# A fused graph block on eight cores: the first of four inputs loaded in two 64-row halves, one on each load queue

## The chip, the cores and the metric

The program runs on all 8 NeuronCores of one Trainium2 chip. Each core handles 4 of the 32 graphs (inputs numbered 0 to 3 here) and exchanges nothing with the others. Time is device time in microseconds of the slowest core. A core has TensorE (PE in the profile), VectorE (DVE), ScalarE (ACT), GpSimd (POOL) and SyncE (SP). SyncE and ScalarE each issue loads from their own instruction queue, and all loads of a core share its 16 DMA engines.

## What is computed

Per graph, `x` is 256 x 128 and `adj` is 256 x 256, all fp32. The reference, cut to what matters:

```
h = relu(layernorm(x));  x = x + gnn(h)          # conv1, 17-tap conv2, message passing, gates
h = relu(layernorm(x));  x = x + attention(h, adj)

gnn:  c = relu(bn1(conv1(h)));  x_conv = relu(bn2(conv17(c)) + h)
      s = h @ w_se.T + b_se;  A = exp(-|s_i - s_j|^2);  x_nmp = A @ relu(h @ w_msg.T + b_msg)
      a GRU cell on [x_conv, x_nmp] with state h   # w_ih, w_hh: the "gate" weights
attention:  Xp = h @ W_a;  S = Xp Xp^T / norms;  softmax over edges of leaky(S);  elu(att @ h + bias)
```

## The kernel before

Each engine has one hand-written instruction order, and the engines are joined by semaphores only. An input of 256 x 128 lies in SBUF as 128 rows of two tiles, so a row of the load is 1024 bytes and one input is 128 KB. Every constant, weight and input is loaded once at the start, and the four outputs are stored at the end.

**Loads.** SyncE issues, in this order: `x_in[0]` (L357), `fronts` (L358: the batch-norm vectors and the conv1 and message weights), four pieces of the 17 conv taps (L359 to L362, into `raw`), inputs 2 and 3 in one load (L363), `adjT[0]` (L364), the gate weights `g_w` (L365, 576 KB), `adjT[1]`, `a_w`, two `adj_in`, `att_b`. ScalarE issues `x_in[1]` (L565) and `bias_rows` (L566) ahead of its own work.

**First work on VectorE.** Its order is `stats1(0)`, `aggregates1(0)`, `stats1(1)`, `aggregates1(1)`, `norm_vars` (needs `fronts`), `bias_high` (needs `bias_rows`), `xn1_(0)`, `bias_low`, `xn1_(1)`. `stats1(b)` waits for input b (L675, statistics at L677), `aggregates1` is L683. GpSimd makes `rstd1` from the mean and variance (L381, L384). `xn1_(0)` (L689) waits for that rstd, but stands on VectorE behind everything that input 1, `fronts` and `bias_rows` are needed for.

**TensorE.** It starts with 11 warm-up products on a constant tile (L1092), then transposes `xn1[0]` (`hT_(0)`, L1099), runs conv1 and the messages of graphs 0 and 1 (L1105, L1112, L1115), the conv products of the pair (L1146), and reaches `dist(0)` (L1131), for which ScalarE writes `dl` and `dr` (L495).

**ScalarE.** After its two load issues and `dist_pads` (L486) it copies `hT` (L224), makes the conv inputs, then in order: `gate_rounded(2)` (L221 on `g_w`, waits for the gate weights), `h_rounded(1)`, `gate_rounded(0)`, `dist_operands(0)` (L495). So `dist(0)` on TensorE stands behind the landing of `g_w` by way of ScalarE's order.

Of the kernel before, what the change touches and what calls it, by code (L numbers as in the profile page):

```python
# [7 lines left out]
P = 128  # L8
# [16 lines left out]
X_GROUPS = ((0,), (1,), (2, 3))  # L25
# [39 lines left out]
def build(nc, x0, x1_in, x23, adj, adj_t, front, bias, w_a, att_in, w_taps0, w_taps1, w_taps2, w_taps3, w_gates, out):  # L65
# [6 lines left out]
    with ctx:  # L72
# [9 lines left out]
        def sem(name):  # L82
            return ctx.enter_context(nc.semaphore(name))

        def sems(name, count):
            return [sem(f"{name}{i}") for i in range(count)]
# [26 lines left out]
        x_in = [x_all[:, b, :, :] for b in range(B_CORE)]  # L113
# [49 lines left out]
        x_loaded, stored = sems("x_loaded", len(X_GROUPS)), sem("stored")  # L163
# [187 lines left out]
        @block.sync  # L351
        def _(sp):
            def store(b):
                sp.wait_ge(y_done[b], NT)
                sp.dma_start(out[b], y_out[b][:, :, :]).then_inc(stored, 16)

            sp.dma_start(x_in[0], x0).then_inc(x_loaded[0], 16)  # L357
            sp.dma_start(fronts[:, :], front).then_inc(front_loaded, 16)  # L358
            sp.dma_start(c2_w[:, LOADS[0][0]:LOADS[0][1], :], w_taps0).then_inc(taps_loaded[0], 16)  # L359
            sp.dma_start(c2_w[:, LOADS[1][0]:LOADS[1][1], :], w_taps1).then_inc(taps_loaded[1], 16)  # L360
            sp.dma_start(c2_w[:, LOADS[2][0]:LOADS[2][1], :], w_taps2).then_inc(taps_loaded[2], 16)
            sp.dma_start(c2_w[:, LOADS[3][0]:LOADS[3][1], :], w_taps3).then_inc(taps_loaded[3], 16)  # L362
            sp.dma_start(x_all[:, 2:4, :, :], x23).then_inc(x_loaded[2], 16)  # L363
            sp.dma_start(adjT[0][:, :, :], adj_t[0]).then_inc(adjT_loaded[0], 16)  # L364
            sp.dma_start(g_w[:, :, :], w_gates).then_inc(gate_loaded, 16)  # L365
            sp.dma_start(adjT[1][:, :, :], adj_t[1]).then_inc(adjT_loaded[1], 16)
            sp.dma_start(a_w[:, :], w_a).then_inc(a_loaded, 16)
            sp.dma_start(adj_in[0][:, :, :], adj[0]).then_inc(adj_loaded[0], 16)
            sp.dma_start(adj_in[1][:, :, :], adj[1]).then_inc(adj_loaded[1], 16)
            sp.dma_start(att_b[:, :], att_in.broadcast_to([P, D])).then_inc(att_loaded, 16)  # L370
            for b in range(B_CORE):
                store(b)
            sp.wait_ge(stored, 16 * B_CORE)
# [94 lines left out]
        def _(act):  # L468
# [90 lines left out]
            def v_pos_(b, t):  # L559
# [2 lines left out]
                act.activation(y_out[b][:, t, :], bank[:, BANK_PV[NT * b + t], 0:D], ACT.Relu,  # L562
                               scale=rinv[b][:, t:t + 1]).then_inc(v_pos_done, 1)

            act.dma_start(x_in[1], x1_in).then_inc(x_loaded[1], 16)  # L565
            act.dma_start(bias_rows[:, :], bias).then_inc(bias_loaded, 16)  # L566
            dist_pads()
# [104 lines left out]
        @block.vector  # L672
        def _(dve):
            def stats1(b):
                dve.wait_ge(x_loaded[min(b, len(X_GROUPS) - 1)], 16)  # L675
                for t in range(NT):
                    last = dve.bn_stats(stat1[b][:, t, :], x_in[b][:, t, :])  # L677
                last.then_inc(stat1_done, 1)
# [225 lines left out]

            dve.memset(bias_ones[:, :].bitcast(fp32), 1.0).then_inc(ones_made, 1)  # L905
            stats1(0)
            aggregates1(0)
            stats1(1)
            aggregates1(1)
            norm_vars()  # L910
# [16 lines left out]
            emb_(1)  # L927
            d_lo(dve, 0)
            stats1(2)
            emb_high(0)  # L930
            tap_sums(2)
# [634 lines left out]
```

## Time and profile before

| | before |
|---|---|
| median of 3 runs | 74.28 us (73.46 to 74.32) |
| the profiled execution's own time | 73.74 us |
| span of its slowest core (core 3) | 71.8 us; the eight cores 70.9 to 71.8 |
| PE busy on that core | 65.2 us (91%) |
| DVE / ACT / POOL busy | 58.8 / 45.8 / 15.5 us |
| DMA | 5.24 MB, nearly all of it in the first 20 us |

The span runs from a core's first to its last instruction; the device time of the same execution is 1.94 us longer. The page describes the slowest core. A row of the timeline gives a start, a duration, the engine, the line and the tiles, and in brackets the idle time ahead of it with what ended it. "PEld" is the weight load of a product, and "SPq" or "ACTq" the queue on which a load is issued; the duration of such a row is the issue alone. The landing of a load stands in the DMA view.

### The profile page before, as it was taken

To read this page: it belongs to the slowest core of one execution; us is meant where nothing else is said; L and a number is where in the kernel's file an instruction comes from. 1 tells how busy PE (TensorE), PEld (TensorE's weight loads), DVE (VectorE), ACT (ScalarE), POOL (GpSimd) and SP (SyncE) were. 2 spreads that over 40 slices of the span, in tenths; PEclk is the share of its full clock that TensorE was granted. 3 is DMA by queue.
4 is the path that set the end of the run, shared out by engine and by line. 5 is a ranking of instruction groups with operands and counts; after the bars stand their busy time and mean duration, and the time that the engine had idled before them with its cause. 6 is when DMAs were issued, how large, how long until landed. Compare 5 with 4: busy or idle time off the path is not lost.

```text
span 71.8 us, 1649 instructions; the slowest of 8 cores (70.9 to 71.8 us)
## 1 busy us (share of the span) xinstructions
PE 65.2 (91%) x466; PEld 60.8 (85%) x466; DVE 58.8 (82%) x221; ACT 45.8 (64%) x130; POOL 15.5 (22%) x56
## 2 busy tenths in 40 slices
PE   4998979998899999999999999999999999789800
PEld 4996869997899999999999999989999779687600
DVE  0089899999599996978995748988789999999970
ACT  0992599539953807499422540266959789999940
POOL 5878000409400000000005000600342343300000
PEclk9999999999999999999999999999999999999998
DMA  0988999998200000000000000000000000002122
GB/s 4 210 174 234 331 319 278 295 333 325 78 8 0 0 5 0 9 0 0 0 0 0 0 0 0 9 0 0 0 0 5 0 0 9 0 0 73 61 73 85
DMA packets 2788, 5.24 MB, mean 73 GB/s; under 512 B 315, under 2 KB 1500, under 8 KB 2780
## 3 DMA queue, kind: packets, MB, share of 16 engines
q1 hardware_dynamic: 2592, 4.99, 23.7%
q10 hardware_dynamic: 188, 0.15, 0.6%
q8 instruction: 4, 0.07, 0.3%
q14 instruction: 4, 0.03, 0.1%
HBM read 4.61 MB, written 0.52 MB: 72 GB/s over the span
## 4 chain that ended last, share of the span: by engine, by line
PE 59%; DMA 15%; ACT 9%; SPq 5%; DVE 4%; issue 3%; DVEq 1%
PE bank L1146 16%; DMA g_w<-w_gates_dram 15%; PE bank L1086 6%; PE bank L1087 6%; PE bank L1088 6%; PE bank L1139 5%; PE bank L1297 4%; ACT edge L550 3%; PE bank L1293 3%; PE bank L1131 2%; ACT xn L556 2%; PE bank L1115 1%; PE bank L1105 1%; ACT raw L221 1%; ACT dr L495 1%
## 5 line engine op out<-in xcount | busy, mean ns | idle before, releaser
L393 POOL TENSOR_TENSOR var<-mv,eps 128x2 f32<-128x2 f32 x4 | 1.0, 239 | 27.9 <-DVE mv L844 27.9
L1092 PE MATMUL bank<-bias_ones 128*128 128x128 f32 x24 | 5.4, 416 | 1.0 <-DVE bias_ones L905 1.0
L1092 PEld LDWEIGHTS bank<-bias_ones 128*128 128x128 f32 x24 | 5.1, 321 | 1.0 <-DVE bias_ones L905 1.0
L1146 PE MATMUL bank<-cv_hi,c_wl 128*128 128x256 f32 x34 | 5.4, 285 | 0.0
L1146 PE MATMUL bank<-cv_lo,c_wh 128*128 128x256 f32 x34 | 5.3, 286 | 0.0
L1318 PE MATMUL bank<-r_t,raw 128*128 128x128 f32 x32 | 4.9, 287 | 0.1
L1146 PE MATMUL bank<-cv_hi,c_wh 128*128 128x256 f32 x34 | 4.9, 283 | 0.0
L399 POOL TENSOR_TENSOR imag<-mag,half 128x2 f32<-128x2 f32 x4 | 2.8, 689 | 9.3 <-ACT adjT L540 9.3
L1318 PEld LDWEIGHTS bank<-r_t,raw 128*128 128x128 f32 x32 | 4.1, 191 | 0.6 <-ACT raw L221 0.6
L1146 PEld LDWEIGHTS bank<-cv_hi,c_wl 128*128 128x128 f32 x34 | 4.6, 189 | 0.0
L1146 PEld LDWEIGHTS bank<-cv_lo,c_wh 128*128 128x128 f32 x34 | 4.6, 189 | 0.0
L1146 PEld LDWEIGHTS bank<-cv_hi,c_wh 128*128 128x128 f32 x34 | 4.5, 189 | 0.0
L1297 PE MATMUL bank<-z_t 128*128 128x256 f32 x16 | 4.4, 389 | 0.0
L550 ACT ACTIVATE edge<-edge,rmin 128x256 f32<-128x256 f32 x8 | 4.0, 506 | 0.5 <-DVE rmin L877 0.5
L1139 PE MATMUL bank<-edge,msg 128*128 128x256 f32 x16 | 4.0, 384 | 0.0
L525 ACT ACTIVATE z_t<-bank,gate_b 128x256 f32<-128x256 f32 x4 | 1.9, 473 | 3.2 <-PE bank L1088 3.2
L677 DVE BATCH_NORM_STATS2 stat<-x_in 128x6 f32<-128x128 f32 x8 | 1.9, 280 | 2.5 <-DMA x_in<-x_dram 2.5
L1086 PE MATMUL bank<-n_hi,g_wh 128*128 128x256 f32 x12 | 3.9, 328 | 0.0
L1086 PE MATMUL bank<-h_hi,g_wh 128*128 128x256 f32 x12 | 3.9, 326 | 0.0
L1146 PE MATMUL bank<-cv_hi,c_sh 128*128 128x256 f32 x18 | 3.5, 292 | 0.5 <-issue 0.5
L1146 PE MATMUL bank<-cv_lo,c_sh 128*128 128x256 f32 x18 | 3.7, 299 | 0.0
L1146 PE MATMUL bank<-cv_hi,c_sl 128*128 128x256 f32 x18 | 3.7, 294 | 0.0
(182 smaller groups left out, 229.4 us busy)
## 6 DMA issues: line engine op xcount, KB each, us to landing
adjT<-adj_t_dram SPq DMA_DIRECT2D x2, 512.0 KB, 10.1
adj_in<-adj_dram SPq DMA_DIRECT2D x2, 512.0 KB, 13.0
raw<-w_taps_dram SPq DMA_DIRECT2D x3, 256.0 KB, 6.9
g_w<-w_gates_dram SPq DMA_DIRECT2D x1, 576.0 KB, 10.7
out_dram<-msg SPq DMA_DIRECT2D x4, 128.0 KB, 1.8
raw<-w_taps_dram SPq DMA_DIRECT2D x1, 320.0 KB, 5.9
x_in<-x_dram SPq DMA_DIRECT2D x1, 256.0 KB, 7.8
fronts<-front_dram SPq DMA_DIRECT2D x1, 137.0 KB, 3.7
```

The costliest lines, as they stand in the source:

```text
L399: pool.tensor_tensor(imag[b][:, :], mag2[b][:, :], half[:, 0, :], ALU.pow).then_inc(imag_done, 1)
L525: act.activation(z_t[b][:, :], ps_cols(BANK_ZI[b]), ACT.Tanh, scale=0.5, bias=gate_b[:, 1:2]).then_inc(z_t_done, 1)
L550: act.activation(att[b][:, t, :], att[b][:, t, :], ACT.Exp, scale=-1.0, bias=rmin[b][:, t:t + 1], accum_out=rsum[b][:, t:t + 1]).then_inc( ...
L1086: pe.matmul(out, w_hi, v_hi, start=start, stop=False, skip_group_check=shared)
L1087: pe.matmul(out, w_hi, v_lo, start=False, stop=False, skip_group_check=shared)
L1088: return pe.matmul(out, w_lo, v_hi, start=False, stop=stop, skip_group_check=shared)
L1092: pe.matmul(bank[:, n, 0:P], bias_ones[:, :].bitcast(fp32), bias_ones[:, :].bitcast(fp32), start=True, stop=True)
L1139: last = pe.matmul(ps_cols(BANK_NMP[b]), msg[b][:, m, :], edge[b][:, m, :], start=(m == 0), stop=(m == NT - 1))
L1146: last = pe.matmul(out, (w_lo if term == LH else w_hi)[:, m, :], (v_lo if term == HL else v_hi)[:, :, of], start=(start and n == 0), stop= ...
L1293: pe.matmul(ps_cols(BANK_XP[b]), a_w[:, :], h2T[b][:, :], start=True, stop=True).then_inc(xp_steps[b], 1)
L1297: pe.matmul(ps_cols(BANK_SCORE[NT * b + t]), xpT[b][:, t * P:(t + 1) * P], xpT[b][:, :], start=True, stop=True).then_inc(score_mm, 1)
L1318: last = pe.matmul(bank[:, BANK_PV[NT * b + t], 0:D], probT[b][:, m, t * P:(t + 1) * P], h2b[b][:, m, :], start=(m == 0), stop=(m == NT - 1))
```

## The change

Input 0 is no longer loaded by one instruction of 128 rows on SyncE. SyncE issues rows 0 to 63, ScalarE rows 64 to 127 ahead of its other two loads, and both add to the same semaphore, so `stats1(0)` waits for 32 instead of 16. Input 1 and `bias_rows` are issued by ScalarE as before, one place later.

```
-            sp.dma_start(x_in[0], x0).then_inc(x_loaded[0], 16)
+            sp.dma_start(x_in[0][0:P // 2], x0[0:P // 2]).then_inc(x_loaded[0], 16)
             sp.dma_start(fronts[:, :], front).then_inc(front_loaded, 16)
...
+            act.dma_start(x_in[0][P // 2:P], x0[P // 2:P]).then_inc(x_loaded[0], 16)
             act.dma_start(x_in[1], x1_in).then_inc(x_loaded[1], 16)
             act.dma_start(bias_rows[:, :], bias).then_inc(bias_loaded, 16)
...
-                dve.wait_ge(x_loaded[min(b, len(X_GROUPS) - 1)], 16)
+                dve.wait_ge(x_loaded[min(b, len(X_GROUPS) - 1)], 32 if b == 0 else 16)
```

The head of ScalarE's queue, where `x_in` in the first row of before is input 1:

```order
 L467 UNCONDITIONAL_BRANCH
-L565 DMA x_in<-x_dram 128x256
-L566 DMA bias_rows<-bias_dram 33x132
+L565 DMA x_in<-x_dram 64x256
+L566 DMA x_in<-x_dram 128x256
+L567 DMA bias_rows<-bias_dram 33x132
 L486 ACT_TABLE_LOAD
```

A 64-row load (half of input 0) is now first, and the loads of input 1 and of the bias, the table load and all that follows stand one load issue further back.

The head of SyncE's queue, where `x_in` is input 0 and `raw` holds the taps:

```order
 L351 UNCONDITIONAL_BRANCH
-L357 DMA x_in<-x_dram 128x256
+L357 DMA x_in<-x_dram 64x256
 L358 DMA fronts<-front_dram 128x274
 L359 DMA raw<-w_taps_dram 128x640
```

Only the size of the first load changes; the order behind it stays.

## Rows read from the trace of the kernel before

**Rows 1.** Spans and mean granted TensorE clock of three of the cores.
```profile
core 0: 70.9 us, clock 0.994
...
core 2: 71.6 us, clock 1.000
core 3: 71.8 us, clock 0.995
```

**Rows 2.** The chain that ended last, core 3: start, us, what.
```profile
4.74 10.73 DMA g_w<-w_gates_dram
```

**Rows 3.** Timeline of core 3 where `dist(0)` starts: start, us, instruction, idle before.
```profile
15.49 0.52 ACT L221 ACTIVATE g_wh<-g_w 128x384 fp32r<-128x384 f32 x1 [1.85 <-DMA g_w<-w_gates_dram]
...
18.22 0.54 PEld L1131 LDWEIGHTS bank<-dr,dl 128*128 128x128 f32 x4 [0.66 <-ACT dr L495]
```

**Rows 4.** Timeline of core 0, ScalarE and TensorE, same places and the first transpose.
```profile
5.99 0.20 PEld L1099 LDWEIGHTS bank<-ident,xn 128*128 128x128 f32 x2 [0.44 <-DVE xn L689]
...
14.25 0.53 ACT L221 ACTIVATE g_wh<-g_w 128x384 fp32r<-128x384 f32 x1 [0.74 <-DMA g_w<-w_gates_dram]
...
17.35 0.55 PEld L1131 LDWEIGHTS bank<-dr,dl 128*128 128x128 f32 x4
```

**Rows 5.** Timeline of core 3, the start: loads issued, first statistics, first transpose.
```profile
0.72 0.41 ACTq L565 DMA_DIRECT2D x_in<-x_dram  x1
...
0.72 0.37 SPq L357 DMA_DIRECT2D x_in<-x_dram  x1
...
1.15 0.42 SPq L358 DMA_DIRECT2D fronts<-front_dram  x1
...
3.48 0.49 DVE L677 BATCH_NORM_STATS2 stat<-x_in 128x6 f32<-128x128 f32 x2 [2.50 <-DMA x_in<-x_dram]
...
4.17 0.45 DVE L677 BATCH_NORM_STATS2 stat<-x_in 128x6 f32<-128x128 f32 x2
...
4.61 0.71 POOL L384 TENSOR_TENSOR rstd<-var,half 128x2 f32<-128x2 f32 x1
...
4.90 0.17 DVE L697 TENSOR_SCALAR bn_v<-fronts 128x2 f32<-128x2 f32 x1
4.98 0.22 DVE L714 CAST bias_parts<-bias_rows 33x132 fp32r<-33x132 f32 x1
...
5.35 0.60 DVE L689 TENSOR_SCALAR xn<-x_in,mv,rstd 128x128 f32<-128x128 f32 x2
...
6.00 0.29 PEld L1099 LDWEIGHTS bank<-ident,xn 128*128 128x128 f32 x2 [0.20 <-DVE xn L689]
...
6.61 0.38 ACT L224 ACTIVATE hT<-bank 128x256 f32<-128x256 f32 x1 [1.27 <-PE bank L1099]
```

**Rows 6.** Timeline of core 0 on VectorE, the second and third steps and `xn1_(0)`.
```profile
4.15 0.45 DVE L677 BATCH_NORM_STATS2 stat<-x_in 128x6 f32<-128x128 f32 x2
...
4.84 0.21 DVE L714 CAST bias_parts<-bias_rows 33x132 fp32r<-33x132 f32 x1
5.33 0.60 DVE L689 TENSOR_SCALAR xn<-x_in,mv,rstd 128x128 f32<-128x128 f32 x2 [0.27 <-POOL rstd L384]
```

**Rows 7.** Timeline of core 2, where input 0 came late.
```profile
4.16 0.49 DVE L677 BATCH_NORM_STATS2 stat<-x_in 128x6 f32<-128x128 f32 x2 [3.18 <-DMA x_in<-x_dram]
...
6.69 0.20 PEld L1099 LDWEIGHTS bank<-ident,xn 128*128 128x128 f32 x2 [1.67 <-DVE xn L689]
```

**Rows 8.** DMA issues of core 3: tile, queue, KB, us from issue to landing.
```profile
fronts<-front_dram SPq DMA_DIRECT2D x1, 137.0 KB, 3.7
x_in<-x_dram ACTq DMA_DIRECT2D x1, 128.0 KB, 2.9
x_in<-x_dram SPq DMA_DIRECT2D x1, 128.0 KB, 2.7
```

**Rows 9.** DMA issues, `fronts` on core 0 and on core 4, least and most of eight.
```profile
fronts<-front_dram SPq DMA_DIRECT2D x1, 137.0 KB, 2.9
...
fronts<-front_dram SPq DMA_DIRECT2D x1, 137.0 KB, 3.9
```

**Rows 10.** Stretches of core 3: engines' busy us, then PEclk, DMA share, GB/s.
```profile
1.75:2.50 0.75, 0.75 (x6) 0.75 (x5) 0.00 (x0) 0.64 (x1) 0.75 (x13) 1.00 0.69 153
2.50:3.00 0.50, 0.50 (x4) 0.50 (x4) 0.00 (x0) 0.50 (x1) 0.44 (x6) 1.00 1.67 314
3.00:3.75 0.75, 0.75 (x5) 0.75 (x5) 0.27 (x2) 0.74 (x3) 0.60 (x4) 1.00 0.58 164
```

## The prediction, made before the changed kernel ran

> **What bounds the kernel now.** I read the spans of the cores first, then the chain that ended last, then the timelines around the two places that the chain points to, and last the landing times of the loads. All times are of the one profiled execution (73.74 us, slowest span 71.8 us).
>
> The slowest span is core 3's, the least core 0's, 0.9 us apart [rows 1]. The chain of core 3 holds no trace of input 0's load: it goes through the gate weights, issued at 4.74 and landed 10.73 us later [rows 2]. ScalarE stood idle 1.85 us for them, and through its order `dist(0)` could start on TensorE only at 18.22, after 0.66 us in which no weights were loaded [rows 3]. From `g_w`'s use at 15.49 to `dist(0)` are 18.22 - 15.49 = 2.73 us. Core 0 is the other kind: its gate weights were used at 14.25, which would allow `dist(0)` at 14.25 + 2.73 = 16.98, but it started at 17.35 with no wait, 11.36 us after the first transpose at 5.99 [rows 4]. So `dist(0)` starts at the later of
>
> - first transpose + 11.36 (TensorE's own work), and
> - use of the gate weights + 2.73 (the load).
>
> What follows is the same on both cores: 70.9 - 17.35 = 53.55 on core 0, 71.8 - 18.22 = 53.58 on core 3 [rows 1, 3, 4]. The start of the kernel therefore reaches the end only on a core whose gate weights come early enough. On core 3 the first form gives 6.00 + 11.36 = 17.36 [rows 5], 0.86 us before the second: a start up to 0.86 us later, or any amount earlier, would not move this core's end. Core 2 shows the first form at its worst: input 0's statistics started at 4.16 there, not 3.48, the transpose at 6.69 [rows 5, 7], `dist(0)` by the formula at 18.05, and its span is 71.6 [rows 1].
>
> **What sets the first transpose.** It waits for `xn1_(0)` on VectorE, which has two things ahead of it. By way of GpSimd: from the start of input 0's statistics to `xn1_(0)` are 5.35 - 3.48 = 1.87 us [rows 5]. By way of VectorE's order: input 1's statistics, its aggregates, `norm_vars` and `bias_high` come first, and where nothing is late this takes 4.84 + 0.21 - 4.15 = 0.90 us from the start of input 1's statistics, leaving VectorE idle for 0.27 us until rstd comes [rows 6]. So with S0 and S1 for the two starts of statistics, `xn1_(0)` starts at the later of S0 + 1.87 and S1 + 0.90, and the transpose 0.65 us after that [rows 5]. Input 1 has 0.27 us to spare now.
>
> **The change part by part.**
>
> *Input 0 earlier.* Now both inputs are issued at 0.72 and land 2.7 and 2.9 us later, at 3.42 and 3.62 [rows 5, 8]: they share the engines. Two inputs are 262 kB. By the stretches, 1.75 to 2.50 moved 115 kB, 2.50 to 3.00 another 157 kB [rows 10], so the first 131 kB were through at about 2.55 and all 262 at about 2.97. If nothing but input 0's halves is in front, its last byte comes up to 0.42 us sooner; it comes no sooner at all if what counts is the fixed part of 2.7 us. Input 0 was already the first of the two to land, and it now waits for the later of two loads, one of them on the queue that landed 0.2 us later. I take 0.25, nearer the upper half because bytes ahead of it really go away. S0 becomes 3.23, and the GpSimd way allows `xn1_(0)` at 5.10.
>
> The Trainium skill, DMA: Bandwidth & Descriptors, section Rules for kernel authors, speaks against this part: two transfers to disjoint partition halves serialize, since both spread over all 16 engines, and one 128-partition transfer is better. Loads of the same size landing 0.2 us apart from one issue time agree with engines that are shared; by that rule alone the sum would have 0 here in place of 0.25.
>
> *Input 1 later.* It is issued behind the half, 0.43 or 0.44 us later (the step from L357 to L358), at 1.16 [rows 5]. If it still took 2.9 us it would land at 4.06. But it now has input 0 ahead of it and `fronts`, issued at the same moment by SyncE, beside it. That is just where `fronts` stands before the change, and `fronts` took 2.9 us on the best core and 3.9 on the worst [rows 9], which gives input 1 a landing between 4.06 and 5.06. By bytes, about 393 kB must be through instead of 262; 272 are by 3.00 and the rest at 164 GB/s is through at 3.74 [rows 10], 0.77 us after 2.97, or landing at 4.39. I take 4.35, near the byte count. S1 is then 4.40 and VectorE's way allows `xn1_(0)` at 5.30.
>
> *Fronts and bias.* `fronts` has the same bytes ahead as before; `norm_vars` started at 4.90 on core 3, about when `fronts` landed (1.15 + 3.7 = 4.85) [rows 5, 8], so this load is close behind input 1 and I leave it there. `bias_rows` moves back with input 1 and has 0.69 us more than it before `bias_high`; I cost it at nothing. Were `fronts` 0.4 us late, at 5.25, `xn1_(0)` would start at about 5.6.
>
> *ScalarE.* One more issue of about 0.44 us ahead of the table load and `dist_pads`. ScalarE is idle 1.27 us before its first `hT` copy [rows 5], and this covers it; without the cover it would cost 0.44. SyncE's half may issue a little faster than 0.37 us; what is behind it waits on DMA engines, not on the issue. The extra semaphore count costs nothing on VectorE.
>
> *Sum at the start.* `xn1_(0)` at the later of 5.10 and 5.30, that is 5.30 for 5.35 before: 0.05 us sooner, where the halves alone would give 0.25. On core 3 even this meets TensorE's warm-up, which leaves only 0.20 us of idle before the transpose [rows 5].
>
> *Gate weights.* The same bytes are ahead of them, all of ScalarE's are through long before they are issued, and the chain does not move. Their use differs by 15.49 - 14.25 = 1.24 us between two cores that run the same order [rows 3, 4], far more than this edit can shift them.
>
> *Sum at the end.* Core 3: nothing, 18.22 stays. A core like core 0: 0.05 us sooner. Core 2: if its input 1 lands 0.2 us behind input 0, as on core 3, and then 0.77 later, S1 is 4.16 + 0.2 + 0.77 = 5.13 and `xn1_(0)` starts at 6.03, where it was 4.16 + 1.87 = 6.03: its span stays 71.6. The slowest stays at 71.8 us, and the execution at 73.74 us. This execution lies 0.54 us under the median of the three runs and inside their spread (73.46 to 74.32), which I take to be the scatter of the loads on whichever core is last. The mean of all four executions is 73.95, and I predict 74.0 us.
>
> **The rivals.**
>
> *Faster: the halves carry through.* Input 1 lands by 4.15, the 0.25 to 0.42 us of input 0 reach the transpose, and the slowest core is one of core 0's or core 2's kind. For it: the 0.27 us that input 1 has to spare, and core 2's late input 0. Against it: core 3's wait for gates, and the 0.20 us left by the warm-up. It gives 73.4 to 73.7.
>
> *Slower: input 1 holds up input 0's work.* VectorE is in order, so behind the wait of `stats1(1)` stand `norm_vars`, `bias_high`, `xn1_(0)`, and with it TensorE and all the rest. It decides when S1 passes S0 + 0.97; with an unmoved input 0 that is a landing later than 4.40. At 5.06, as `fronts` on core 4, `xn1_(0)` starts at 6.01, 0.66 us late; on core 3 the 0.86 us of slack still hides it, on a core as late as core 2 it adds 0.7 or so to 71.6, which is 0.5 over the slowest now. On 73.74 to 74.28 that gives 74.3 to 74.9.
>
> *The change does not do what it says.* By the fixed part of a load, input 0 lands at 3.42 as before; then input 1 alone moves, and the end is the forecast's plus up to 0.2: 74.0 to 74.3. By the skill's rule above this is how it comes out.
>
> *The gate weights move.* They land half a microsecond sooner or later on the core that is last, for reasons of the shared memory: 73.3 or 74.8.
>
> **How the numbers follow.** The forecast (nothing measurable, offsets at the start lost behind the gate weights or each other) has 0.45, not what it says 0.2, slower by input 1 0.17, faster 0.1, gates moved 0.08. All lie between 73.3 and 74.9, and with one more slow landing at 75.0. I give 73.3 to 74.9. Two per cent of 74.28 is 1.5 us, about what a measurement of this kernel can tell from no change; no case reaches it either way, except two mishaps together: faster 0.02, within 0.95, slower 0.03.
>
> **What the profile after would show.** Input 0's statistics at about 3.2 to 3.3 (wrong if 3.45 or later); input 1's at about 4.4, with an idle ahead that a load ended (wrong if still straight behind the aggregates); `xn1_(0)` at about 5.3, waiting no more for rstd; `dist(0)` = transpose + 11.36 or gates + 2.73, and the rest 53.5 us. The prediction is wrong if the rest changes, if TensorE's clock drops in the start (core 2 idled 1.67 us there at a granted clock of 1.000 overall [rows 1, 7]), or if gate weights land elsewhere on all cores.

## The result, and the profile after

The changed kernel takes 77.65 us (median of 4 runs, 77.39 to 78.10) where the kernel before takes 74.20 us beside it (4 runs, 73.46 to 74.32). The ratio is 1.052, with a 95% interval of 1.047 to 1.057: slower, and outside the predicted range of 73.3 to 74.9. The profiled execution took 77.64 us. The program has a slower state too, in which the cores of a die run longer at a lower granted clock; medians and ranges are over all runs, ratios over those in the faster state.

The spans and the granted clocks of the changed kernel, for [rows 1]:

```profile
core 1: 75.5 us, clock 0.955
...
core 3: 74.1 us, clock 0.970
...
core 5: 75.1 us, clock 1.000
```

Every core is longer, by 2.3 us at least (core 3 was 71.8), and the mean clock fell on seven of the eight. The eighth, core 5, is recorded at 1.000, but its products slowed down like the others' (below). The slowest is now core 1. Its chain of waits in the first 9.3 us (start, us, what) replaces the one through the gate weights [rows 2]:

```profile
0.73 0.56 ACTq L565
...
1.33 0.71 ACTq L566
...
2.08 5.58 DMA bias_rows<-bias_dram
```

The chain runs through ScalarE's queue: the new half (L565), input 1 (L566), then `bias_rows`, which lands at 7.66, and only then VectorE writes `xn1_(0)` and TensorE transposes it. The start of core 1 in the timeline, for [rows 5] (lines from L565 on are one higher than before):

```profile
0.72 0.54 SPq L357 DMA_DIRECT2D x_in<-x_dram  x1
0.73 0.56 ACTq L565 DMA_DIRECT2D x_in<-x_dram  x1
...
1.32 0.55 SPq L358 DMA_DIRECT2D fronts<-front_dram  x1
1.33 0.71 ACTq L566 DMA_DIRECT2D x_in<-x_dram  x1
...
3.33 0.49 DVE L678 BATCH_NORM_STATS2 stat<-x_in 128x6 f32<-128x128 f32 x2 [2.35 <-DMA x_in<-x_dram]
...
5.55 0.49 DVE L678 BATCH_NORM_STATS2 stat<-x_in 128x6 f32<-128x128 f32 x2 [1.45 <-DMA x_in<-x_dram]
...
7.69 0.22 DVE L715 CAST bias_parts<-bias_rows 33x132 fp32r<-33x132 f32 x1 [1.31 <-DMA bias_rows<-bias_dram]
...
7.83 0.59 DVE L690 TENSOR_SCALAR xn<-x_in,mv,rstd 128x128 f32<-128x128 f32 x2
...
8.47 0.29 PEld L1100 LDWEIGHTS bank<-ident,xn 128*128 128x128 f32 x2 [3.14 <-DVE xn L690]
```

Four things are to be seen. A half takes longer to issue (0.54 and 0.56 us) than the whole input did (0.37 and 0.41), and `fronts` and input 1 are issued at 1.32 and 1.33, not at 1.15 and 0.72. Input 0's statistics start at 3.33, and on seven cores at 3.19 to 3.33, where the forecast was 3.23. Input 1's start at 5.55 here and at up to 6.69 on core 2, behind an idle VectorE (forecast 4.40, with 5.06 as the latest landing). And the bias, costed at nothing, ends the next wait, 1.31 us here, 0.2 us or more on all cores but one. The landings of core 1 in the DMA view (tile, queue, KB, us from issue), for [rows 8]:

```profile
fronts<-front_dram SPq DMA_DIRECT2D x1, 137.0 KB, 4.0
x_in<-x_dram ACTq DMA_DIRECT2D x1, 128.0 KB, 4.2
x_in<-x_dram SPq DMA_DIRECT2D x1, 64.0 KB, 2.1
x_in<-x_dram ACTq DMA_DIRECT2D x1, 64.0 KB, 2.6
```

Input 1 takes 4.2 us from its issue, 4.2 to 5.3 on the eight cores, where it took 2.9 to 3.7. `fronts`, issued at the same moment on SyncE's queue, lands 0.2 to 2.3 us before it on every core, so the queue may have a part in the lateness that no run here separates. In stretches of core 1 (engines' busy us, then PEclk, DMA share, GB/s), against core 3 of before, whose clock was 1.00 in the same stretches:

```profile
6.00:8.00 2.00, 0.00 (x0) 0.00 (x0) 0.66 (x6) 0.25 (x1) 1.52 (x3) 1.00 0.97 281
8.00:12.00 4.00, 3.48 (x13) 2.90 (x14) 2.77 (x12) 1.06 (x3) 0.07 (x1) 0.52 0.98 320
12.00:15.50 3.50, 3.50 (x16) 3.09 (x16) 2.46 (x9) 2.74 (x7) 0.00 (x0) 0.57 0.95 299
```

TensorE does nothing at all from 6 to 8 us. When it resumes, its clock is at the lower of its two levels (1.2 in place of 2.4 GHz) for most of the next 7.5 us. The first pair of conv1 products took 0.70 us before and takes 1.22 us now (core 3 of before, then cores 1 and 5 of after):

```profile
7.04 0.70 PE L1105 MATMUL bank<-hT,fronts 128*128 128x256 f32 x2 [0.25 <-ACT hT L224]
```
```profile
9.64 1.22 PE L1106 MATMUL bank<-hT,fronts 128*128 128x256 f32 x2
```
```profile
9.69 1.22 PE L1106 MATMUL bank<-hT,fronts 128*128 128x256 f32 x2
8.00:12.00 4.00, 3.43 (x12) 2.85 (x13) 2.85 (x12) 1.01 (x3) 1.23 (x2) 1.00 0.96 307
```

On core 5 the record of the clock stays at 1.00 in the stretch in which the products take the longer time. So a recorded 1.000 alone doesn't show that the clock held; the duration of a known product, or the time from the transpose to `dist(0)`, does.

**The account.** By the prediction's own terms the rest after the first transpose is 11.36 + 53.55 = 64.91 us at full clock. Core 1's transpose at 8.47 would end at 73.4, which is 1.6 over the old slowest span of 71.8: that is the late start, with the gate weights' slack already taken off. It ended at 75.5: 2.1 us are left for the clock. Together 3.7 of the 3.9 us between the two profiled executions; the time outside the span grew from 1.94 to 2.14 us. The same subtraction gives 1.1 to 1.3 us for the clock on cores 2, 3, 4, 6 and 7, 1.9 on core 0 and 1.7 on core 5.

### The profile page after: what moved, and what is told of

Read it like the earlier page. It is cut to its first block, busy times and chain, and to the rows that moved or that the text cites. A ratio compares the mean times of both kernels' runs of the same rounds, so it can differ in the third digit from the quotient of the medians.

```text
span 75.5 us, 1650 instructions; the slowest of 8 cores (74.1 to 75.5 us)
## 1 busy us (share of the span) xinstructions
PE 67.1 (89%) x466; PEld 62.6 (83%) x466; DVE 58.6 (78%) x221; ACT 45.9 (61%) x130; POOL 15.5 (21%) x56
## 4 chain that ended last, share of the span: by engine, by line
PE 72%; DVE 10%; DMA 7%; issue 3%; ACTq 2%; ACT 1%; DVEq 1%
PE bank L1147 26%; DMA bias_rows<-bias_dram 7%; PE bank L1087 6%; PE bank L1089 6%; PE bank L1088 6%; PE bank L1140 5%; PE bank L1106 4%; PE bank L1298 4%; PE bank L1116 3%; PE bank L1294 3%; PE bank L1100 2%; DVE edge L878 2%; DVE xn L897 2%; DVE msg L309 1%; PE bank L1132 1%
## 5 line engine op out<-in xcount | busy, mean ns | idle before, releaser
L1100 PE MATMUL bank<-ident,xn 128*128 128x128 f32 x8 | 2.1, 354 | 2.9 <-DVE xn L690 2.9
L224 ACT ACTIVATE hT<-bank 128x256 f32<-128x256 f32 x4 | 1.5, 385 | 4.7 <-PE bank L1100 4.7
L1100 PEld LDWEIGHTS bank<-ident,xn 128*128 128x128 f32 x8 | 1.2, 179 | 3.4 <-DVE xn L690 3.1
```

The source lines that it names most:

```text
L1100: last = pe.transpose(bank[:, BANK_HT[b], t * P:(t + 1) * P], xn1[b][:, t, :], ident[:, :])
```

## The experiments

The theory after the first look was: **input 1 lands late, VectorE's order passes this on to `xn1_(0)`, and TensorE, idle for 2.4 to 3.4 us, restarts at the low clock.** The rivals were other causes for the lateness (the halves, the place in the queue, the taps beside it, the time of issue), and other places for the cost.

### The two parts of the loss

More warm-up products in the changed kernel, so that TensorE has no gap:

```
-            warm(11, 0)
+            warm(22, 0)
```

> The changed kernel with 22 warm-up products on TensorE instead of 11, so that TensorE is busy until about 8.1 us instead of 5.5. Loads are untouched. Theory A (the loss is a late first transpose plus a clock that is low after TensorE's idle of 2.2 to 3.2 us): the transpose stays at 8.0 to 8.7, the weight of a first conv1 product falls from 634 ns back to about 380 ns, and the kernel is 1.5 to 2 us faster than the changed one, some 75.8 to 76.2. Theory B (the clock fell for another reason, such as the loads running beside TensorE): no gain, 77.5 or more.

75.92 us (75.58 to 76.15), ratio 1.028 (1.022 to 1.034). The transposes start at 7.70 to 9.19, against 8.00 to 8.71 in the changed kernel, so they are still late; on three cores the longer warm-up itself holds them by 0.35 to 0.83 us. Core 1 in the timeline:

```profile
9.19 0.20 PEld L1100 LDWEIGHTS bank<-ident,xn 128*128 128x128 f32 x2 [0.31 <-DVE xn L690]
...
20.55 0.55 PEld L1132 LDWEIGHTS bank<-dr,dl 128*128 128x128 f32 x4
```

`dist(0)` is at 9.19 + 11.36 = 20.55 to the hundredth: nothing is lost behind the transpose. By the ratios, filling the gap takes back 1.052 - 1.028 = 0.024 of 74 us, or 1.8 us: the clock's part. The other 0.028, or 2.1 us, are the late start. Each of the two ratios is uncertain by about 0.4 us.

The converse: the kernel before with its loads untouched, and only the first transposes held until the second piece of taps has landed.

```
             warm(11, 0)
+            pe.wait_ge(taps_loaded[1], 16)
             hT_(0)
```

> The kernel before, with its loads as they were, and the first transpose on TensorE held until the second piece of taps has landed (about 8.4 us, where the changed kernel has it; 6.0 before). Theory A (only when TensorE starts and what it idled before matters): same as the changed kernel within 0.7 us, 77.0 to 78.3, with the clock low after the idle. Theory C (the loss is in the loads or in VectorE's late work, not in TensorE's start): 75.5 or less.

77.40 us (76.88 to 77.61), ratio 1.049 (1.043 to 1.055). On core 1 the transposes start at 7.33, `dist(0)` at 18.69, which is 11.36 later. On core 2:

```profile
8.03 0.20 PEld L1099 LDWEIGHTS bank<-ident,xn 128*128 128x128 f32 x2 [2.29 <-DMA raw<-w_taps_dram]
...
20.82 0.31 PEld L1131 LDWEIGHTS bank<-dr,dl 128*128 128x128 f32 x2
```

12.79 later, so 1.43 us of low clock behind an idle time of 2.29. So a late first transpose is enough for a loss of this size, without any change to a load. That the size agrees so well is in part chance: the transposes start at 7.33 to 9.27 here, and at 8.00 to 8.71 in the changed kernel.

### Why input 1 is late

**Halves on one queue.** Both halves on SyncE, ScalarE's queue as before.

```
             sp.dma_start(x_in[0][0:P // 2], x0[0:P // 2]).then_inc(x_loaded[0], 16)
+            sp.dma_start(x_in[0][P // 2:P], x0[P // 2:P]).then_inc(x_loaded[0], 16)
...
-            act.dma_start(x_in[0][P // 2:P], x0[P // 2:P]).then_inc(x_loaded[0], 16)
```

> Both halves of input 0 issued by SyncE, one behind the other, ScalarE's queue as in the kernel before (input 1 first). If input 1's place behind a half on ScalarE's queue is what makes it late: input 1 lands at about 3.6 to 3.9 again and the time is that of the kernel before within 0.5 us. If splitting a load into 64-row halves itself is what costs (its issue took 0.54 us against 0.37): everything behind it on SyncE moves by about 0.7 us, fronts lands near 5.5 and the time is 0.5 to 1.5 us over before.

76.26 us (76.03 to 76.30), ratio 1.034 (1.029 to 1.038). Core 1:

```profile
1.33 0.57 SPq L358 DMA_DIRECT2D x_in<-x_dram  x1
...
5.00 0.49 DVE L678 BATCH_NORM_STATS2 stat<-x_in 128x6 f32<-128x128 f32 x2 [4.02 <-DMA x_in<-x_dram]
```

Input 1, again the first on its queue, lands 2.2 to 2.4 us after its issue on all cores, and the bias is waited for by none. What is late now is the second half of input 0, issued at 1.33: the statistics start at 4.59 to 5.19. The lateness stays with the load that is issued at 1.33, whichever it is and on either queue. Neither expected time came, since both left input 0's second half out.

**Both inputs halved,** each with one half on each queue, so that the same 262 KB stand at the head of the two queues as before.

```
+            sp.dma_start(x_in[1][0:P // 2], x1_in[0:P // 2]).then_inc(x_loaded[1], 16)
...
-            act.dma_start(x_in[1], x1_in).then_inc(x_loaded[1], 16)
+            act.dma_start(x_in[1][P // 2:P], x1_in[P // 2:P]).then_inc(x_loaded[1], 16)
```

> Both inputs are split: SyncE issues the first halves of inputs 0 and 1, ScalarE the second halves, then fronts and bias as before. If input 1 is late because ScalarE's queue alone carries it beside SyncE's many queued loads: its half of 64 KB there still meets fronts and taps, but with half the bytes; it lands about 1 us sooner than in the changed kernel, at 4.3 to 5.2, and the time lies between the two, 75 to 76.5. If it is late because of issue slots alone: input 1's second half is issued at 1.3 as now and lands as late, 5.5 to 6.6, and the time stays above 77.

76.31 us (76.04 to 77.04), ratio 1.036 (1.028 to 1.045), a time as the first expectation had it and landings between the two. Input 0's statistics start at 3.18 to 3.45, input 1's at 5.06 to 5.49, behind the same bytes with which they started at 4.15 to 4.85 before. In the mean of the eight cores this is 5.26 for 4.29: 1.0 us for a second half issued 0.6 us later. So the count of bytes ahead, on which the prediction's 4.35 rested, does not give the landing. Bytes count too: with a whole input 1 in the changed kernel, and `fronts` and the taps beside it, the mean is 6.28.

**No halves, second place.** The kernel before with ScalarE's two loads exchanged.

```
-            act.dma_start(x_in[1], x1_in).then_inc(x_loaded[1], 16)
             act.dma_start(bias_rows[:, :], bias).then_inc(bias_loaded, 16)
+            act.dma_start(x_in[1], x1_in).then_inc(x_loaded[1], 16)
```

> The kernel before with the two loads of ScalarE exchanged: bias_rows first, input 1 second, nothing halved. If the second place behind any load is what makes input 1 late: it is issued at about 1.4, lands at 5.2 or later and the time is 76.5 to 78, as the changed kernel. If the halves of 64 rows make it late (smaller packets per engine, slower issue): input 1 is issued at 1.4 and lands 2.9 us later, 4.3, no transpose is late and the time is 73.5 to 74.5.

76.91 us (75.80 to 77.35), ratio 1.041 (1.035 to 1.047). Core 1:

```profile
1.35 0.36 ACTq L566 DMA_DIRECT2D x_in<-x_dram  x1
...
5.38 0.49 DVE L677 BATCH_NORM_STATS2 stat<-x_in 128x6 f32<-128x128 f32 x2 [1.41 <-DMA x_in<-x_dram]
```

Nothing is halved, only 17 KB stand ahead of input 1 on its queue, and it lands 3.5 to 4.9 us after its issue on the eight cores. Input 0, whole and alone at first, has its statistics at 3.03 to 3.63, 3.23 in the mean, where the halves gave 3.35 and the kernel before 3.60. What the halves seemed to bring comes from input 1's going out later, and can be had without them.

**Without the taps beside it.** The changed kernel, where SyncE issues the taps and all that follows only when input 1 has landed.

```
             sp.dma_start(fronts[:, :], front).then_inc(front_loaded, 16)
+            sp.wait_ge(x_loaded[1], 16)
             sp.dma_start(c2_w[:, LOADS[0][0]:LOADS[0][1], :], w_taps0).then_inc(taps_loaded[0], 16)
```

> The changed kernel, but SyncE issues the taps and all that follows only once input 1 has landed (fronts is still issued behind its half of input 0). If input 1 is late because its load on ScalarE's queue shares the engines with the large tap loads that SyncE queues beside it: input 1 lands about 2.9 us after its issue at 1.33, at 4.2 to 4.5 in place of 5.5 to 6.6, and the first transpose comes at about 5.9 to 6.5. If the lateness lies in the second place of a queue as such (each load behind another one waits a fixed time): input 1 still lands at 5.0 or later. The taps themselves start 2.6 us late or more, so the whole time may be no better than 76 either way; the landing decides.

76.80 us (76.39 to 77.39), ratio 1.046 (1.041 to 1.051). Input 1's statistics at 5.40 to 5.67 (5.55 to 6.69 with the taps), no wait for the bias, transposes at 6.91 to 7.17. So the taps account for most of what lies above 5.5 and for the late bias, but with only `fronts` and the bias in flight beside it, input 1 still takes 4.0 to 4.3 us. The total hardly gains, as the gate weights are now late: ScalarE waits 1.86 us for them on core 1, until 17.14. The stretches of core 0 in this kernel show what input 1 waits for:

```profile
3.00:3.75 0.75, 0.75 (x5) 0.75 (x5) 0.41 (x2) 0.75 (x1) 0.60 (x4) 1.00 1.22 167
3.75:4.50 0.75, 0.75 (x6) 0.75 (x5) 0.32 (x3) 0.74 (x2) 0.43 (x3) 1.00 0.00 0
4.50:5.25 0.75, 0.75 (x5) 0.75 (x5) 0.00 (x0) 0.75 (x3) 0.67 (x1) 1.00 0.43 146
```

**For 0.75 us no packet of this core's loads starts,** with input 1 unfinished. (The rate counts a packet where it starts. The share of 1.22 in the stretch before, more than 16 busy engines would give, says that some packets that started there ran on for long.) The kernel before nearly stands still at the same place, and the changed one as well (core 0 of before, then of after):

```profile
2.00:3.00 1.00, 1.00 (x7) 1.00 (x6) 0.00 (x0) 1.00 (x1) 0.94 (x12) 1.00 0.87 275
3.00:3.75 0.75, 0.75 (x5) 0.75 (x5) 0.29 (x2) 0.74 (x3) 0.60 (x4) 1.00 1.95 225
3.75:5.00 1.25, 1.25 (x8) 1.25 (x7) 1.18 (x10) 1.25 (x4) 0.80 (x3) 1.00 0.40 31
```
```profile
2.00:3.00 1.00, 1.00 (x7) 1.00 (x6) 0.00 (x0) 0.14 (x1) 0.94 (x12) 1.00 0.79 148
3.00:4.00 1.00, 1.00 (x7) 1.00 (x7) 0.67 (x4) 1.00 (x1) 0.81 (x4) 1.00 1.53 168
4.00:5.00 1.00, 1.00 (x7) 1.00 (x7) 0.06 (x1) 0.99 (x3) 0.78 (x2) 1.00 0.46 32
```

Before, 275 + 0.75 x 225 = 444 KB pass from 2.00 us to the standstill, and both inputs are among them. After, 148 + 168 = 316 KB pass, less than the 393 KB that the prediction counted up to input 1's last byte.

Not every core shows it. On core 3 of before, whose stretches the prediction read [rows 10], the loads go on; in the changed kernel they are slow there, but do not stand (before, then after):

```profile
3.75:5.00 1.25, 1.25 (x8) 1.25 (x7) 1.18 (x10) 1.25 (x4) 0.78 (x3) 1.00 0.92 192
```
```profile
2.00:4.00 2.00, 2.00 (x12) 2.00 (x11) 0.71 (x4) 1.23 (x1) 1.74 (x15) 1.00 0.98 147
4.00:5.00 1.00, 1.00 (x7) 1.00 (x7) 0.02 (x1) 0.99 (x3) 0.82 (x2) 1.00 0.83 165
```

After, 294 + 165 = 459 KB have started by 5.00 us on core 3, and input 1 lands at 1.33 + 4.7 = 6.03 all the same. So the standstill is not the whole cause of the lateness.

**Late but first.** The kernel before, where ScalarE waits for the identity matrix before it issues input 1. So input 1 is late by issue time, first on its queue, whole, and SyncE's loads are as ever.

```
+            act.wait_ge(ident_made, 1)
             act.dma_start(x_in[1], x1_in).then_inc(x_loaded[1], 16)
```

> The kernel before, nothing halved and the order of both queues unchanged; ScalarE only waits for the identity matrix (made on GpSimd at 1.46 us) before it issues input 1. So input 1 is issued at about 1.5 us, as late as in the changed kernel (1.33) or a little later, but as the first load of its queue. Theory A, the second place in the queue makes it late: as first load it still lands 2.7 to 2.9 us after its issue, at 4.2 to 4.4, its statistics start at 4.3 to 4.5, xn1_(0) waits for rstd or bias_rows and starts by 5.6 to 6.0, first transpose 6.2 to 6.7, TensorE's clock stays up, ratio 0.99 to 1.015. Theory B, the time of issue makes it late, since what is not through when the stream of loads stalls at about 4 us lands only behind the stall: it lands 3.5 us or more after its issue, at 5.0 to 6.0 us, transpose at 7 or later, ratio 1.02 to 1.06.

77.98 us (77.05 to 78.53), ratio 1.049 (1.044 to 1.054). Core 3:

```profile
1.49 0.42 ACTq L566 DMA_DIRECT2D x_in<-x_dram  x1
...
6.81 0.49 DVE L678 BATCH_NORM_STATS2 stat<-x_in 128x6 f32<-128x128 f32 x2 [3.16 <-DMA x_in<-x_dram]
```

It lands 4.4 to 6.9 us after its issue on the eight cores of the profiled execution, which is the slowest of the four (78.53 us); that is later still than expected. The place in the queue is refuted as the cause, and with it the theory that I held after the exchange of the bias: second place costs because it means a later issue.

**Both late.** The same wait on both queues, which moves all loads by 0.77 us and keeps their distances.

```
+            sp.wait_ge(ident_made, 1)
             sp.dma_start(x_in[0], x0).then_inc(x_loaded[0], 16)
...
+            act.wait_ge(ident_made, 1)
             act.dma_start(x_in[1], x1_in).then_inc(x_loaded[1], 16)
```

> The kernel before, with both queues held: SyncE and ScalarE wait for the identity matrix before their first load, so both inputs are issued at about 1.5 us in place of 0.72, 0.77 us later, in the same order and at the same distance. Theory A (an absolute time: what is issued later than about 1.3 us is cut by the standstill at 4 to 5 us wherever it stands in order): one or both inputs land 4 us or more after their issue, S1 at 5.5 or later, transpose at 7.5 or later, the clock drops, ratio 1.04 to 1.06. Theory B (input 1 is late only against SyncE's loads, and the standstill moves with the first load): both inputs land 2.7 to 2.9 us after their issue as before, everything at the start moves by 0.77 us, S0 4.25, S1 4.95, transpose 6.8, and the standstill shows at about 4.8 to 5.8; ratio 1.005 to 1.02.

75.42 us (75.25 to 75.46), ratio 1.024 (1.020 to 1.027). Input 1 lands 2.6 to 3.3 us after its issue, input 0 2.4 to 3.0, and nothing waits for the bias. Core 3, the timeline and then a stretch:

```profile
1.49 0.41 ACTq L567 DMA_DIRECT2D x_in<-x_dram  x1
...
5.24 0.45 DVE L679 BATCH_NORM_STATS2 stat<-x_in 128x6 f32<-128x128 f32 x2
...
7.08 0.20 PEld L1101 LDWEIGHTS bank<-ident,xn 128*128 128x128 f32 x2 [1.87 <-DVE xn L691]
...
19.89 0.55 PEld L1133 LDWEIGHTS bank<-dr,dl 128*128 128x128 f32 x4
```
```profile
4.50:5.50 1.00, 0.90 (x8) 0.71 (x7) 0.91 (x6) 1.00 (x4) 0.09 (x1) 1.00 0.42 49
```

Input 1 is issued at 1.49 here as in the run before, yet it is on time: the same issue time, and the only difference is that SyncE's loads are not ahead. On this core the loads now nearly stand still from 4.5 to 5.5. So what decides is not the time of issue as such but how long after SyncE's first loads an input is issued. Whether it is late because the loads slow down before it is through, or because other loads' packets go ahead of it, is not shown: the first fits core 0, the second core 3. The ratio is above the 1.02 that I expected at most, for a second reason: three cores that idled 1.59 to 1.87 us restarted at the low clock. Core 3 needs 19.89 - 7.08 = 12.81 us from transpose to `dist(0)`, core 1, after 1.22 us of idle, 11.49.

### Through which order

**`xn1_(0)` first.** The changed kernel, where VectorE writes `xn1_(0)` ahead of everything that needs input 1, `fronts` or the bias.

```
+            xn1_(0)
             stats1(1)
             aggregates1(1)
             norm_vars()
             bias_high()
-            xn1_(0)
```

> The changed kernel with VectorE's order changed: xn1 of graph 0 ahead of input 1's statistics, norm_vars and bias_high. If what the late loads hold up is mainly graph 0's work behind VectorE's in-order wait: the first transpose comes at about 5.8 to 5.9, 0.1 to 0.2 us before that of the kernel before, graph 1's transpose still at 8.5 to 9, and the time falls by 1 to 2.5 us to 75.2 to 76.6. If the lateness passes through graph 1 and the messages (which need bias_rows) all the same: 77 or more.

75.24 to 78.20 us over 5 runs, median 76.40, too scattered for a ratio, so the total decides nothing here; the profiled execution is the fastest, at 75.24. There `xn1_(0)` starts at 5.10 to 5.53, S0 + 1.87 on every core, as the prediction's first form has it, the transposes at 5.75 to 6.19, and the clock holds (first conv1 products 0.70 us on all cores). Core 2 shows where the lateness goes instead:

```profile
5.75 0.20 PEld L1100 LDWEIGHTS bank<-ident,xn 128*128 128x128 f32 x2 [0.50 <-DVE xn L690]
6.93 0.49 DVE L678 BATCH_NORM_STATS2 stat<-x_in 128x6 f32<-128x128 f32 x2 [1.23 <-DMA x_in<-x_dram]
...
9.44 0.20 PEld L1100 LDWEIGHTS bank<-ident,xn 128*128 128x128 f32 x2 [2.47 <-DVE xn L690]
...
19.41 0.55 PEld L1132 LDWEIGHTS bank<-dr,dl 128*128 128x128 f32 x4
```

TensorE waits 2.47 us for input 1's own transposes, and `dist(0)` comes 13.66 after the first transpose. The order on VectorE carries input 1's lateness to input 0's work, but this order is not the whole loss: input 1's own transposes, which in the kernel before follow the first ones by 1.2 to 1.4 us, wait for it too.

**Gate weights first,** in the kernel before: `g_w` is loaded ahead of `adjT[0]`.

```
+            sp.dma_start(g_w[:, :, :], w_gates).then_inc(gate_loaded, 16)
             sp.dma_start(adjT[0][:, :, :], adj_t[0]).then_inc(adjT_loaded[0], 16)
-            sp.dma_start(g_w[:, :, :], w_gates).then_inc(gate_loaded, 16)
```

> The kernel before with the gate weights loaded ahead of adjT of the first pair. By the prediction's second form the slowest cores are bound by the landing of the gate weights (dist(0) = use of gates + 2.73): they should land 1 to 1.8 us sooner, no ScalarE wait of over 0.3 us is left, dist(0) starts 11.36 us after the first transpose on all cores, and the time falls by 0.2 to 0.8 us, to 73.2 to 73.7. If the gates were not what bound them: no change, or slower where adjT is now late for the edge product.

73.56 us (73.17 to 73.72, 12 runs) against 73.67, ratio 0.999 (0.996 to 1.001): no measurable difference, though the waits for the gate weights are gone. The slowest core is then one whose input 0 came late: core 1 has its transpose at 6.86 and `dist(0)` at 18.23, the very time at which core 3's came before [rows 3]. The gate weights bound core 3 as predicted, but removing them buys nothing, for a start like core 2's [rows 7] stands just behind. One expectation failed: on five cores `dist(0)` comes 11.57 to 12.06 us after the transpose, not 11.36, of which 0.34 on core 7 is a wait for VectorE's `cv_lo`; the rest was not traced.

**Both orders together,** `xn1_(0)` first and gate weights first, in each of the two kernels (the edits are those above).

> The kernel before with two orders changed: VectorE writes xn1_(0) ahead of input 1's statistics, norm_vars and bias_high, and SyncE loads the gate weights ahead of adjT[0]. Theory A (xn1_(0) is S0 + 1.87 by way of GpSimd and nothing else, and the transpose follows 0.65 later): with S0 at 3.45 to 3.5, xn1_(0) 5.3, transpose 6.0 as before, so nothing is gained except on cores where input 1 or bias_rows were late; ratio 0.990 to 1.000. Rival: input 1's work, now behind xn1_(0), delays the second graph's transposes and with them conv1; then dist(0) starts later than the first transpose + 11.36, ratio 1.00 to 1.02.

> The changed kernel with the same two orders. Theory A (all of the loss came through VectorE's order): S0 3.2 to 3.3, xn1_(0) 5.1 to 5.2, transpose 5.8 at the earliest by the end of the warm-up, clock 1.00, and it is level with before_xn_gates or up to 0.25 us faster; ratio 0.985 to 1.000. Rival (input 1 so late that its own transposes and bias_parts hold up TensorE): TensorE waits for xn of graph 1 or for the biased products 0.5 to 2 us behind the first transposes, dist(0) at transpose + 12 or more, ratio 1.01 to 1.03.

The kernel before with both: 74.66 us median, ratio 1.011 (1.006 to 1.017). The changed one: 76.21 us (75.92 to 76.28), ratio 1.034 (1.031 to 1.037). The rival of both expectations holds, with the second ratio a little above its 1.03. Core 3 of the first, which has nothing late:

```profile
6.04 0.20 PEld L1099 LDWEIGHTS bank<-ident,xn 128*128 128x128 f32 x2 [0.34 <-DVE xn L689]
...
8.41 0.20 PEld L1099 LDWEIGHTS bank<-ident,xn 128*128 128x128 f32 x2 [1.16 <-DVE xn L689]
...
18.38 0.55 PEld L1131 LDWEIGHTS bank<-dr,dl 128*128 128x128 f32 x4
```

VectorE waits for rstd with input 1's work behind it, the second transposes wait 1.16 us, and `dist(0)` is 12.34 after the first, not 11.36. The order of the kernel before uses that wait for input 1's statistics. In the changed kernel the second transposes wait 1.4 to 2.5 us, five cores dip in clock, and the 0.25 us won on input 0 are lost. Neither order makes the halves pay, and no version here beats the kernel before.

## Why the prediction was wrong

**Input 0 sooner: right in size, and the halving adds nothing to it.** It came 0.25 us sooner in the mean (forecast 3.23, measured 3.19 to 3.33 on seven cores). But whole, with input 1 issued at 1.35 to 1.38, it came at 3.23 in the mean. The reason that the prediction gave, input 1's bytes going away from beside it, is the one that the runs bear out. The Trainium skill, DMA: Bandwidth & Descriptors, section Rules for kernel authors, advises one 128-partition transfer since two to disjoint halves serialize. The rows agree: two halves issued together land 2.1 and 2.6 us later on core 1, one behind the other, and gain nothing over one load. Taken by itself the rule would have put this term at 0; the 0.25 us came from input 1's move.

**The formulas: right where nothing else is late.** `xn1_(0)` at the later of S0 + 1.87 and S1 + 0.90 (5.10 for an S0 of 3.23 with `xn1_(0)` first; with input 1 alone late, core 3 has S1 at 6.81 and `xn1_(0)` at 7.68), 0.65 us to the transpose, `dist(0)` 11.36 after the transpose at full clock (20.55 and 18.69 to the hundredth), 53.5 us behind it. They leave out the bias, which decided in the changed kernel, and input 1's own transposes.

**Input 1's landing: the step that failed.** The prediction had 4.35, "near the byte count", with 5.06 as the far end from `fronts`. Measured are 5.5 to 6.6. The byte count carried the 164 GB/s of core 3 on to 3.74 us. In the changed kernel core 3 had 294 KB by 4.00 and ran at 165 GB/s then, so 393 KB were started at about 4.6; with the 0.65 us that the prediction had between the last byte and the landing (3.62 - 2.97) this estimate gives 5.25, and measured is 6.03. About half of the miss on this core is thus the later start and the slower stream. The other half, why input 1 is not among the first 393 KB, stays open. On core 0 the stream gave 316 KB by 4.00 and then nearly stood; there the trace of before had shown it, but not on core 3, the only core whose stretches were read. Nor was `fronts` the upper bound that it was taken for: it was issued 0.43 us after the first load, input 1 now 0.61 after.

**The issue of a half: mis-sized.** "A little faster than 0.37" was 0.54, so that input 1 went out at 1.33, not 1.16. The first data came later too: on core 3 none starts from 1.75 to 2.00 us, where 123 GB/s ran before.

**The bias: a second miss.** It was costed at nothing with 0.69 us to spare. It is issued at 2.08 in place of 1.17, with the taps beside it, and is the last thing that `xn1_(0)` waits for on core 1 (7.69 + 0.14 = 7.83). Without it core 1's S1 of 5.55 would have given 6.45. `fronts`, left at 4.85, landed at 4.3 to 6.0, but nothing waited for it.

**The clock: named, but put at nothing in the sum.** The prediction lists a drop as what would make it wrong, and took comfort from core 2's 1.67 us of idle at a clock of 1.000. It is worth about 1.8 of the 3.9 us. Idle times of 1.59 to 1.87 us did cost the clock on three cores of another run, and 1.38 us on core 3 with both inputs halved, so core 2's row was luck, not a margin.

**The rival** "input 1 holds up input 0's work" was the right mechanism, with a chance of 0.17 and its price cut off at 0.66 us by the bound on input 1. Its point of decision (S1 past S0 + 0.97) was passed by 1.2 us or more on every core. The gate weights' slack of 0.86 us could hide only so much: no core waits for them in the changed kernel.

## What to carry to other kernels

Where loads at a kernel's start feed the critical path, their moment of issue relative to the first load matters beside the bytes: here a step back of 0.6 us with the same bytes cost 1.0 us. Issue each one at once, and price any step back by experiment and not by a byte count. Before a rate is carried on, read the stretches beyond, and on all cores: core 0 nearly stood still where core 3 went on at 192 GB/s. When a start is delayed on an engine that has been warmed up, the price is the delay plus the slower clock after it, and extra warm-up products can cover the second part (1.8 of 3.9 us here).

## What the runs showed of the hardware

- On some cores the stream of loads nearly stands still for about 1 us, some 2 us after its first data: 31 GB/s from 3.75 to 5.00 on core 0 of before, 0 from 3.75 to 4.50 with the taps held, 49 from 4.50 to 5.50 on core 3 with all loads 0.77 us later. On core 3 of before it went on at 192 GB/s from 3.75 to 5.00. It does not need the taps. Its cause was not found and stays open.
- A 64-row load that is the first of its queue takes 0.54 to 0.57 us to issue on either queue, one of 128 rows of the same width 0.36 to 0.42 when it is the first or has no half ahead of it. Behind a half `fronts` took 0.55 too, input 1 0.71 to 0.84, and a second half 0.56 to 0.58 on SyncE's queue and 0.73 to 0.86 on ScalarE's.
- How much idle time TensorE can have at this place before it restarts at the low clock is not one number. It cost nothing on core 2 of before (1.67 us) and on core 1 with ScalarE's two loads exchanged (1.89 us). It cost about 1.4 us on three cores with both queues late (1.59 to 1.87 us) and 1.2 us on core 3 with both inputs halved (1.38 us). In the changed kernel 2.4 to 3.4 us cost 1.1 to 2.1 us.
- The recorded granted clock can miss a slow stretch: it reads 1.00 on core 5 of the changed kernel from 8 to 12 us, while the first conv1 products take 1.22 us there and not 0.70.
